# Table loads moved onto the one load queue behind the first samples, in a conditioned residual stack

## The diff under test

The four tables are no longer issued by ScalarE but by SyncE, on the queue of all other large loads: bup behind x and W2 of sample 1, Wup behind W2 of sample 2, gamma and beta behind x of sample 3. W2 of sample 0 is issued only once W0 has landed, behind b2 and W1 of sample 0. The small loads are spread anew over the two queues and counted on separate semaphores, so that the sort waits for the three id columns alone. On VectorE the sorted ids are copied out between the sine and the cosine reduction of the angles. On GpSimd the first power is done in two pieces of 16 columns, and the fold of W0 stands before the remainder of x of sample 0.

```diff
@@ -129,6 +129,8 @@
         power, sine, cosine = (x3[2][:, n * F:(n + 1) * F] for n in range(3))
 
         subjects_loaded = sem("subjects_loaded")
+        power_loaded = sem("power_loaded")
+        freq_loaded = sem("freq_loaded")
         small_loaded = sem("small_loaded")
         bup_loaded = sem("bup_loaded")
         wup_loaded = sem("wup_loaded")
@@ -221,11 +223,15 @@
         @block.sync
         def _(sp):
             sp.dma_start(irows[:, B:2 * B], subject.partition_broadcast(P)).then_inc(subjects_loaded, 16)
-            for n, ids_dram in ((2, category), (3, language)):
+            for n, ids_dram in ((1, subject), (2, category)):
                 sp.dma_start(icols[:, n:n + 1], ids_dram.rearrange("a b -> b a")).then_inc(small_loaded, 16)
 
             sp.sem_inc(w0_lo_made, 2)
             sp.sem_inc(b0_made, 1)
+
+            def table(rows_dram):
+
+                return rows_dram.rearrange("l d -> (l d)").partition_broadcast(P)
 
             def loads_of(j, s, n):
 
@@ -285,20 +291,25 @@
             sp.dma_start(x_in[0][:, :], xT[0:1].rearrange("o p c n -> p (o c n)")).then_inc(x_loaded[0], 16)
             sp.wait_ge(subjects_loaded, 16)
             fetch_w0(sp.value_load(irows[0:1, B:B + 1], min_val=0, max_val=S - 1))
-            sp.wait_ge(small_loaded, 16 * 6)
-            load_w2(0, 0, 0)
+            sp.wait_ge(small_loaded, 16 * 3)
             load_b2(0, 0, 0)
             load_w1(0, 0, 0)
+            sp.wait_ge(w0_loaded, 32)
+            load_w2(0, 0, 0)
             sp.wait_ge(ids_made, 2)
             load_x(1, 1, 1)
             load_w2(1, 1, 1)
+            sp.dma_start(bup_sb[:, :], table(bup)).then_inc(bup_loaded, 16)
+            load_x(2, 2, 2)
             load_b2(1, 1, 1)
             load_w1(1, 1, 1)
-            load_x(2, 2, 2)
+            load_w2(2, 2, 2)
             load_w0(1)
-            load_w2(2, 2, 2)
+            sp.dma_start(wup_sb[:, :], Wup.rearrange("p l d -> p (l d)")).then_inc(wup_loaded, 16)
             load_x(3, 3, 3)
             load_w0(2)
+            sp.dma_start(gamma_sb[:, :], table(gamma)).then_inc(gamma_loaded, 16)
+            sp.dma_start(beta_sb[:, :], table(beta)).then_inc(beta_loaded, 16)
             load_w0(3)
 
             def step(s, k, j):
@@ -401,10 +412,11 @@
                 pool.tensor_tensor(x3[s % X3B][:, :], x3[s % X3B][:, :], beta_sb[:, bass.ds(lang * D, D)], ALU.add)\
                     .then_inc(x3beta_made, 1)
 
-            pool.wait_ge(small_loaded, 16 * 6)
-            powers(slice(0, F // 2))
+            pool.wait_ge(power_loaded, 16 * 2)
+            powers(slice(0, F // 4))
+            powers(slice(F // 4, F // 2))
+            fold_w0(0)
             rest_of_x(0)
-            fold_w0(0)
             powers(slice(F // 2, F))
             fold_w2(0)
             pool.wait_ge(ids_made, 2)
@@ -437,15 +449,11 @@
         @block.scalar
         def _(act):
 
-            act.dma_start(dt_col, delta_t.rearrange("a b -> b a")).then_inc(small_loaded, 16)
-            act.dma_start(amp_row, amp_tok.rearrange("n o -> (n o)").partition_broadcast(P)).then_inc(small_loaded, 16)
-            act.dma_start(freq_row, freq_tok.rearrange("n o -> (n o)").partition_broadcast(P)).then_inc(small_loaded, 16)
-            act.dma_start(icols[:, 1:2], subject.rearrange("a b -> b a")).then_inc(small_loaded, 16)
+            act.dma_start(dt_col, delta_t.rearrange("a b -> b a")).then_inc(power_loaded, 16)
+            act.dma_start(amp_row, amp_tok.rearrange("n o -> (n o)").partition_broadcast(P)).then_inc(power_loaded, 16)
+            act.dma_start(icols[:, 3:4], language.rearrange("a b -> b a")).then_inc(small_loaded, 16)
+            act.dma_start(freq_row, freq_tok.rearrange("n o -> (n o)").partition_broadcast(P)).then_inc(freq_loaded, 16)
             act.dma_start(b1_sb[:, :], b1T).then_inc(b1_loaded, 16)
-
-            def table(rows_dram):
-
-                return rows_dram.rearrange("l d -> (l d)").partition_broadcast(P)
 
             def make_diag(s):
 
@@ -510,12 +518,7 @@
                 act.activation(x3T[:, :], ps_x3T[:, :], ACT.Copy).then_inc(x3T_made, 1)
 
             round_x(0)
-            act.wait_ge(w0_loaded, 32)
-            act.dma_start(bup_sb[:, :], table(bup)).then_inc(bup_loaded, 16)
-            act.dma_start(wup_sb[:, :], Wup.rearrange("p l d -> p (l d)")).then_inc(wup_loaded, 16)
             round_w0(0)
-            act.dma_start(beta_sb[:, :], table(beta)).then_inc(beta_loaded, 16)
-            act.dma_start(gamma_sb[:, :], table(gamma)).then_inc(gamma_loaded, 16)
             act.wait_ge(angles_reduced, 1)
             act.activation(sine, angle_sin, ACT.Sin).then_inc(trig_made, 1)
             act.wait_ge(angles_reduced, 2)
@@ -560,7 +563,7 @@
                 dve.wait_ge(chained, chain[0])
 
             dve.wait_ge(subjects_loaded, 16)
-            dve.wait_ge(small_loaded, 16 * 6)
+            dve.wait_ge(small_loaded, 16 * 3)
             dve.wait_ge(places_made, 2)
             link(dve.tensor_copy(cols[:, 0:4], icols[:, :]))
             link(dve.tensor_copy(place_row, irows[:, 0:B]))
@@ -586,6 +589,8 @@
             link(dve.tensor_reduce(earlier, same, mybir.AxisListType.X, ALU.add))
             dve.tensor_scalar(cols[:, 4:5], earlier, 0.0, None, ALU.is_equal).then_inc(onehot_made, 1)
 
+            dve.wait_ge(power_loaded, 16 * 2)
+            dve.wait_ge(freq_loaded, 16)
             link(dve.tensor_scalar(ang, freq_row[:, ::2], dt_col, None, ALU.mult))
             for red, shift in ((angle_sin, 0.0), (angle_cos, 0.25)):
                 link(dve.tensor_scalar(turns, ang, 0.5 / PI, shift, ALU.mult, ALU.add))
@@ -598,15 +603,16 @@
                                                   op0=ALU.mult, op1=ALU.add))
                 link(dve.tensor_scalar(red, red, shift * 2 * PI, None, ALU.add))
                 dve.tensor_scalar(red, red, PI_BELOW, -PI_BELOW, ALU.min, ALU.max).then_inc(angles_reduced, 1)
-
-            dve.wait_ge(sorted_done, 1)
-            dve.tensor_copy(ids[:, 0:4 * B], ps_x3T[0:1, :]).then_inc(ids_made, 1)
-            dve.tensor_copy(ids[:, 4 * B:6 * B], ps_l2[0:1, 0:2 * B]).then_inc(ids_made, 1)
+                if red is angle_sin:
+                    dve.wait_ge(sorted_done, 1)
+                    dve.tensor_copy(ids[:, 0:4 * B], ps_x3T[0:1, :]).then_inc(ids_made, 1)
+                    dve.tensor_copy(ids[:, 4 * B:6 * B], ps_l2[0:1, 0:2 * B]).then_inc(ids_made, 1)
+
             dve.wait_ge(consts_made, 3)
 
             def coefficients():
 
-                dve.wait_ge(power_made, 2)
+                dve.wait_ge(power_made, 3)
                 dve.wait_ge(trig_made, 2)
                 for wide, trig in ((sin_of, sine), (cos_of, cosine)):
                     dve.tensor_tensor(wide.rearrange("p (f e) -> p f e", e=2),
```

## The program it belongs to

```python
# x: (128, 128, 512) float32; one subject, category, language id and delta_t per sample
x = x + (einsum('bnh,boh->bno', x, W0[subject]) + b0[subject][:, None, :])      # 8 subjects

a = amplitudes[None, :] ** delta_t[:, None]                                     # 64 pairs of rows
ang = frequencies[None, :] * delta_t[:, None]
c, s = a * cos(ang), a * sin(ang)
x0, x1 = rows 0 and 1 of each pair
x = x + [c * x0 - s * x1, s * x0 + c * x1]

x = x + (einsum('bsd,bdh->bsh', x, W2[category]) + b2[category][:, None, :])    # 64 categories

h = relu(einsum('bsh,bha->bsa', x, W1[language]) + b1[language])                # 9 ids, 128 wide
z = x + einsum('bsa,bah->bsh', h, Wup[language]) + bup[language]
x = x + layernorm(z) * gamma[language] + beta[language]
```

## The kernel as it stood

| what | value |
| --- | --- |
| measured time, median of 3 | 1194.78 us (1194.77 to 1194.89) |
| the profiled execution's own time | 1191.34 us |
| its span in the profile | 1189.5 us |
| busy: PE, DVE, POOL, ACT | 94%, 85%, 68%, 49% |
| mean granted TensorE clock | 0.978 |
| moved by DMA | 291.83 MB, mean 245 GB/s |
| the four tables (queue of ScalarE) | 10.62 MB with the small loads |
| first slices of 29.7 us, GB/s | 311, 362, 220, 230 |
| first slices, PE busy tenths | 3, 5, 9, 9 |

### One profiled run, no edit

One profiled execution on the slowest core, in us unless ns is written; L12 is line 12 of the kernel. 1 busy time (PEld: TensorE's weight loads), 2 busy tenths in 40 slices (PEclk: granted clock), 3 DMA queues, 4 the chain that ended last, 5 costly groups with the idle time before them and its releaser, 6 DMA issues.

```text
span 1189.5 us, 27885 instructions
## 1 busy us (share of the span) xinstructions
PE 1123.6 (94%) x5904; PEld 915.5 (77%) x5904; DVE 1008.4 (85%) x1464; ACT 584.2 (49%) x925; POOL 811.2 (68%) x791
## 2 busy tenths in 40 slices
PE   3599999999999999999999999999999999999996
PEld 2488878887788877788887788878887888787874
DVE  5288888888888898888888888888888888899887
ACT  2254554545545545545454555554545545545542
POOL 5266766667666687767877666766766777668674
PEclk8799999999999999999999899999999999999999
DMA  8867886778677678767778776787688677867782
GB/s 311 362 220 230 252 272 208 239 252 285 217 249 249 219 256 276 246 226 243 248 225 267 242 251 219 240 284 247 215 253 281 218 245 252 271 221 258 230 256 79
DMA packets 96407, 291.83 MB, mean 245 GB/s; under 512 B 11328, under 2 KB 11712, under 8 KB 78272
## 3 DMA queue, kind: packets, MB, share of 16 engines
q1 hardware_dynamic: 94896, 279.03, 72.2%
q10 hardware_dynamic: 1296, 10.62, 2.2%
HBM read 256.06 MB, written 33.55 MB: 243 GB/s over the span
## 4 chain that ended last, share of the span: by engine, by line
PE 39%; SPq 34%; issue 16%; DMA 5%; DVE 4%; ACT 1%; POOL 1%; DVEq 1%; ACTq 0%; POOLq 0%
SPq L194 5%; SPq L200 5%; SPq L206 4%; PE ps_l L759 4%; PE ps_l L808 4%; PE ps_hT L828 4%; PE ps_l L798 4%; PE ps_l L802 4%; PE ps_l L776 4%; PE ps_y L837 4%; PE ps_mix L787 4%; SPq L197 3%; SPq L209 3%; SPq L203 3%; SPq L281 2%
## 5 line engine op out<-in xcount | busy, mean ns | idle before, releaser
L377 POOL TENSOR_TENSOR x_lo<-x_in,x_hi 128x512 fp32r<-128x512 f32 x128 | 165.7, 1294 | 226.8 <-DVE w_lo L644 209.7
L644 DVE TENSOR_TENSOR w_lo<-w_in,w_hi 128x1024 fp32r<-128x1024 f32 x256 | 311.7, 1258 | 0.0
L489 ACT ACTIVATE w_hi<-w_in 128x1024 fp32r<-128x1024 f32 x256 | 255.4, 1046 | 6.6 <-PE ps_l L802 6.3
L371 POOL TENSOR_TENSOR w_in<-w_in,ident 128x512 f32<-128x512 f32 x128 | 164.6, 1286 | 51.9 <-DMA w_in<-W 51.1
L454 ACT ACTIVATE ps_diag<-ident,cos 128x128 f32<-128x128 f32 x128 | 47.6, 372 | 289.9 <-DVE mix L621 289.8
L787 PEld LDWEIGHTS ps_mix<-mix,x 128*128 128x128 f32 x1024 | 133.1, 191 | 69.5 <-issue 65.3
L394 POOL TENSOR_TENSOR x3b<-x,bup_sb 128x512 f32<-128x512 f32 x128 | 163.0, 1273 | 10.8 <-DVE x L666 10.8
L401 POOL TENSOR_TENSOR x<-x,beta_sb 128x512 f32<-128x512 f32 x128 | 168.4, 1316 | 0.0
L759 PE MATMUL ps_l<-w_hi,x_hi 128*128 128x512 f32 x512 | 155.7, 427 | 7.2 <-ACT ps_diag L454 4.6
L828 PE MATMUL ps_hT<-x3T,w_in 128*128 128x128 f32 x1024 | 138.8, 279 | 23.9 <-ACT x3T L510 23.9
L672 DVE TENSOR_TENSOR ps_y<-ps_y,x3b 128x512 f32<-128x512 f32 x128 | 89.5, 699 | 73.8 <-PE ps_y L837 72.4
(11 more groups left out here) (86 smaller groups left out, 1697.4 us busy)
## 6 DMA issues: line engine op xcount, KB each, us to landing
w_in<-W SPq DMA_DIRECT2D x128, 1024.0 KB, 6.2
b_in<-b SPq DMA_DIRECT2D x136, 256.0 KB, 5.8
x_in<-xT SPq DMA_DIRECT2D x128, 256.0 KB, 4.9
w_in<-W SPq DMA_DIRECT2D x128, 256.0 KB, 2.7
out<-yb SPq DMA_DIRECT2D x128, 256.0 KB, 5.4
w_in<-W0T SPq DMA_DIRECT2D x8, 1024.0 KB, 4.9
bup_sb<-bup ACTq DMA_DIRECT2D x1, 2560.0 KB, 11.4
wup_sb<-Wup ACTq DMA_DIRECT2D x1, 2560.0 KB, 18.1
```

Source lines behind the costliest of these rows:

```text
L377: pool.tensor_tensor(x_lo[s % 2][:, :], x_in[s % XB][:, :], x_hi[s % 2][:, :].bitcast(fp32), ALU.subtract).then_inc(x_lo_made, 1)
L489: act.activation(w2_hi[:, halves[n]], w2_in[s % WB][:, halves[n]], ACT.Copy).then_inc(w2_hi_made, 1)
L644: dve.tensor_tensor(w2_lo[:, half], w2_in[s % WB][:, half], w2_hi[:, half].bitcast(fp32), ALU.subtract).then_inc(w2_lo_made, 1)
```

## Forecast, written ahead of the run

The prediction took DMA engines to bound the first 70 us, and engine-bound turns of 8.54 us after. It summed 1194.8 - 8.4 (layer 0 of sample 3 sooner) + 0.4 (TensorE's clock) = 1186.8 us, range 1184.3 to 1190.2.

## Measured

About level: a run takes 0.47% less time than it did.

| what | before | with the change |
| --- | --- | --- |
| median of 21 runs each, same chip | 1195.06 us (1190.64 to 1199.53) | 1190.44 us (1185.30 to 1195.00) |
| ratio | | 0.9953, 95% interval 0.9942 to 0.9963 |
| the profiled execution's own time | 1191.34 us | 1190.44 us |
| its span in the profile | 1189.5 us | 1188.6 us |

The kernel is faster by 0.47%: 0.0047 x 1195.06 = 5.6 us, interval 4.4 to 6.9 us.

What follows compares the result with a forecast made beforehand.

Steps and rivals of the forecast that it cites:

- The head is bound by bytes, the turns behind it by the engines and left alone: First 70 us: DMA engines full at 427 GB/s; afterwards engine-bound turns of 8.54 us each, which the change leaves alone.
- The ids ready at 17 us, with the sort about 1 us earlier: Start of head: ids ready at 17 instead of 19.07, by copying before the cosine chain and sorting about 1 us earlier.
- Samples 0 and 1 run ahead, then GpSimd stands at the fold of W2 of sample 3: Turn 1: samples 0 and 1 far ahead, GpSimd waits in order at that fold, before sample 0's up bias and beta.
- W2 of sample 3 lands near 55.5, from 410 GB/s beginning at 19 us: Head's load queue: 14.9 MB up to W2 of sample 3, first bytes near 19, at 410 GB/s, landing near 55.5.
- the list: Queue order after the ids: x, W2, bup, x, b2, W1, W2, Wup, x, gamma, beta, W2; 14.9 MB.
- Fold, up bias, beta, normalisation, layer 0 of sample 3: After W2 of sample 3: beta added near 59.5, layer 0 finished near 60.8 against 69.23 before, 8.4 us sooner.
- 0.4 us lost to TensorE's clock: Turn after TensorE's idling: low clock for part of it, taking 0.4 us off the gain.
- The earlier power and fold are hidden: Turn 0: earlier power and fold of W0 help that turn alone, hidden by the wait for W2 of sample 3.
- The way to a slower time, one queue at 300 GB/s: Head's loads: 300 GB/s instead of 410, W2 of sample 3 near 69, time about 1200 us; slower given 0.03.
- The time, 1186.8 us, range 1184.3 to 1190.2: Whole kernel: 1194.8 - 8.4 + 0.4 = 1186.8 us; chance of over 0.2% faster 0.93.

## Review

### Why the prediction was right on the side and 2 us too good in the size

**The main cause.** The change puts the four shared tables (2.62 MB each) into the one queue of all loads, behind x and W2 of the first samples, and releases that queue 2.07 us earlier, with the sorted ids. Before, on a queue of their own, they starved those loads: from 20 to 31 us the tables' queue moved 4.22 MB and the other 0.39 MB. Now x of sample 1 needs 2.5 us from issue to landing instead of about 11 (issued 19.81, rounded from 31.18), the end of layer 2 of sample 1 is at 46.40 us instead of 60.01, and at sample 4, behind which both kernels run the same turns, that end is at 79.42 instead of 85.65. This lead of 6.23 us is inside the 4.4 to 6.9 us by which the time fell. With the tables issued only once the ids were made (16.89 to 18.83 us, against 13.16 to 15.97 before and 19.22 to 30.08 with the change), but on their own queue, sample 1 ended at 56.25 and the lead was 3.76 us. So a later issue on a queue of their own gives part of the gain, and the order in one queue the rest; the tables on their own queue at the times of the change were not tried.

**The two parts need each other.** The tables moved alone gave a lead of 1.90 us; the small loads, the ids, the powers and the order on GpSimd without the tables gave 1.08; together 6.23. One queue holds back everything until the ids are known: with the tables moved alone the DMA engines ran at 34 GB/s from 15 to 20 us. With the ids copied behind the cosine chain again, all else as changed, the lead was 4.09 us, so that this one move is worth 2.14 us once the tables are in the queue. The rest of the change brings the ids only 0.10 us: with their copy behind the cosine chain they were ready at 18.97 us, and before at 19.07. Of the 4.33 us between the tables alone and the whole change, 3.06 are the later landing of W2 of sample 3 (60.62 against 57.56); the other 1.27 agree with TensorE's rotation and down projection at 2.05 and 1.69 us instead of 1.13 and 1.06 (1.55 us together), which was not isolated in that kernel.

Point by point:

- *The head is bound by bytes, the turns behind it by the engines and left alone.* Right. The rate was 433 GB/s from 30 to 40 us, and the median turn took 8.55 us before and 8.56 after.
- *The ids ready at 17 us, with the sort about 1 us earlier.* Ready at 17.00, but the sort began only 0.40 us earlier (7.16 against 7.56 us). Nearly all came from copying the ids ahead of the cosine chain, 1.97 us.
- *Samples 0 and 1 run ahead, then GpSimd stands at the fold of W2 of sample 3.* Right: it waited 11.81 us there. The lead of 9.09 us at the end of sample 2 is not its doing: that sample waited for its b2, behind W2 of sample 3 in the queue, landed by 58.78.
- *W2 of sample 3 lands near 55.5, from 410 GB/s beginning at 19 us.* This is the term that was mis-sized. It landed at 57.56, 2.06 us later. The rate was nearly as assumed: from 19.00 to 57.56 us the mean was 405 GB/s, with 371 from 20 to 30 us and 433 from 30 to 40, and by 55.5 us 14.80 of the 14.9 MB had moved. But they were not the bytes of the list alone. By 57.56 us the queue had moved 18.87 MB since the start, while all its loads up to W2 of sample 3 come to 18.15 MB (3.21 up to W2 of sample 0, and 14.94). The other 0.72 MB, an estimate from these sizes, belong to loads queued behind W2 of sample 3; b2 of sample 2 and x of sample 4 had landed by 58.78 and 59.48. At 405 GB/s 0.72 MB are 1.8 us, and the lower rate gives the rest.
- *Fold, up bias, beta, normalisation, layer 0 of sample 3.* The waits came in this order, and two sizes were wrong. The chain lacked the two small GpSimd instructions behind beta that make the inverse deviation of the normalisation, 0.19 + 0.56 = 0.75 us, and so promised too much. And the forecast set the end of layer 0 of sample 3 (60.8) against its start before (69.23), which hid 0.7 us of gain, and so promised too little. Start against start the forecast's chain gave 9.1 us; less 2.06 and 0.75 it is 6.3, and the traces have 69.23 - 62.87 = 6.36. That the two errors nearly cancel is luck; what is left between the 8.4 us forecast and the 6.36 us measured is the late landing.
- *0.4 us lost to TensorE's clock.* Too much. Behind layer 0 of sample 3 it cost 0.13 us at most in the changed kernel (a lead of 6.36 there, 6.23 at sample 4): the up projection ran at half rate, 1.91 us, but the rotation behind it had to wait 1.29 us for VectorE anyway.
- *The earlier power and fold are hidden.* Hidden they are, but the power was not earlier either: it ended at 15.51 + 5.42 = 20.93 us, against 20.96 before, as the two pieces of the first power took 5.81 us instead of 5.44 and GpSimd waited 0.84 us for W0 and b0 ahead of the fold. And with the ids copied behind the cosine chain sample 0 was finished at 34.53 instead of 37.97, and sample 4 was 2.14 us behind.
- *The way to a slower time, one queue at 300 GB/s.* Did not come. From 20 to 50 us one queue moved 412 GB/s, where two had moved 421.
- *The time, 1186.8 us, range 1184.3 to 1190.2.* The median was 1190.44, 0.24 us above the range, with the kernel before at 1195.06 over 21 runs instead of the 1194.78 that the forecast began from. Taken from there by the ratio it is 0.9953 x 1194.78 = 1189.2 us, inside the range. The gain is 5.6 us where 8.0 was forecast.

What binds the recovery at 57 to 66 us is not one wait. With W2 of sample 3 loaded ahead of gamma and beta, layer 0 of sample 3 began 1.76 us earlier and sample 4 ended at 79.39 instead of 79.42. With TensorE kept busy besides, it ended at 78.71. The fold and bias on GpSimd, the half clock of TensorE, and b2 of sample 2 and x of sample 4 at the queue's end lie within 2 us of each other; removing one hands the time to the next. Which of them would yield how much if all were removed was not tried.

### What to carry to other kernels

Put large loads that are needed later behind the small ones that are needed now, in the same queue: here a second queue with large packets took most of the engines, 4.22 of 4.61 MB from 20 to 31 us, though the other one held what was needed first. Once all stands in one queue, what releases that queue can set the end of the head: here ids 1.97 us later put sample 4 off by 2.14 us, while sample 0, finished 3.44 us sooner in that same kernel, brought nothing. When summing such a head, allow in the last landing for loads queued behind it that move before it is complete (here 0.7 MB, 1.8 us), follow the chain behind it to the last small instruction, and compare starts with starts.

### What the runs showed of the hardware

- Two queues did not share the DMA engines by bytes. From 24 to 43 us of the kernel before, with loads waiting in both, they moved 358 and 359 packets, but 6.66 and 1.46 MB: 18.6 KB in a packet of the tables' queue and 4.1 KB in one of the other. The Trainium skill, "DMA: Bandwidth & Descriptors", section "Queues, rings and completion order", says that each engine goes round the queues that have work and changes from one to the next at packet boundaries; by that rule, the trace agrees in the count of packets.
- One queue's loads did not land strictly one behind the other. When W2 of sample 3 had landed, about 0.72 MB of the loads behind it had moved too (an estimate: 18.87 MB moved by the queue, less 18.15 MB for all its loads up to that one).
- TensorE waited 4.79 us and was then granted half its clock, 1.2 instead of 2.4 GHz: 0.50 from 60 to 65 us in the kernel with W2 of sample 3 ahead, 1.00 with 16 idle-time matmuls in the gap. How long the low clock lasts varied for much the same gap: with the tables moved alone the rotation, behind an idle stretch of 6.67 us ahead of the transpose, took 2.05 us, and with the ids late, behind one of 6.81 us, 1.13 us.
- VectorE and GpSimd both ran longer side by side. In the kernel with the 16 matmuls, from 64.4 us on, two halves of a split on VectorE took 3.45 us instead of 2.35, and an addition of 128x512 on GpSimd 2.18 instead of 1.27. The Trainium skill, "SBUF — State Buffer", section "SBUF: two separate sides", says that a VectorE instruction with two inputs in SBUF and a GpSimd instruction that reads SBUF exclude each other at a shared pair of ports, and that whichever starts first holds it for its whole instruction. The split and the addition are of these kinds. Here the longer times of both, 1.1 and 0.9 us more, are in line with waiting for one another: the first half took 1.21 us, the addition begun during it was 0.9 us longer than alone, and the second half, begun at 65.5 during the addition, took 2.32 us. No run took one of the two away, so the cause is not isolated.
- Executions of the same turns differ by microseconds: the stretch from sample 4 to sample 127 took 1091.75 to 1104.31 us in eight traces. The turns in which a new W0 is loaded scatter most, that of sample 112 from 11.89 to 14.85 us. A gain of 5 us can't be read from one pair of spans; it can from the same landmark in both timelines.
